# Both expert layers as straight-line programs on five engines, with expert numbers read singly and used as byte offsets into eight weight tiles

**Profile.** The page is one execution under the profiler, slowest core; times in us unless marked ns, Lnnn a source line. Parts: engine busy times, 40 slices in busy tenths (PEclk is TensorE's granted clock), DMA queues, the critical chain, the costliest instruction groups (busy, mean ns, idle before and its releaser), DMA issues.

```text
span 1098.0 us, 26802 instructions
## 1 busy us (share of the span) xinstructions
PE 784.5 (71%) x6974; PEld 613.8 (56%) x6975; DVE 771.3 (70%) x2763; ACT 582.0 (53%) x1068; POOL 559.4 (51%) x526
## 2 busy tenths in 40 slices
PE   2366767727999999993176867666645788888885
PEld 1355656626666666662165756566643566666664
DVE  6788888871788888882257787888764466766665
ACT  3344555300666566651389898889740344444442
POOL 0006766765377777676312255443246255655565
PEclk9677787656999999997579698889875799999999
DMA  9814434114844334431744355450113565333331
GB/s 283 281 40 160 132 125 125 57 50 150 157 86 92 85 84 91 86 74 44 187 115 116 76 119 138 126 136 31 41 42 119 177 174 154 91 93 90 90 82 32
DMA packets 158603, 121.71 MB, mean 111 GB/s; under 512 B 105344, under 2 KB 121614, under 8 KB 158536
## 3 DMA queue, kind: packets, MB, share of 16 engines
q1 hardware_dynamic: 134920, 74.87, 26.3%
q0 software_dynamic: 21024, 41.07, 13.8%
q10 hardware_dynamic: 2592, 5.01, 1.3%
HBM read 61.23 MB, written 47.04 MB: 99 GB/s over the span
## 4 chain that ended last, share of the span: by engine, by line
PE 42%; issue 12%; DVE 11%; POOL 7%; ACT 5%; DMA 4%; ACTq 1%; SPq 1%; DVEq 0%; POOLq 0%
PE ps L955 6%; PE ps L974 6%; PE ps L957 5%; PE ps L956 5%; PE ps L975 5%; PE ps L976 5%; POOL slots L535 5%; PE ps L966 3%; PE ps L1055 2%; DMA xs<-ys 2%; DVE stage L1445 2%; ACT eb L711 1%; PE ps L1045 1%; PE ps L1017 1%; DVE ix L1235 1%
## 5 line engine op out<-in xcount | busy, mean ns | idle before, releaser
L711 ACT ACTIVATE eb<-ps,cw 128x256 f32<-128x256 f32 (+1 forms) x392 | 205.9, 557 | 211.9 <-PE ps L957 192.6
L1407 DVE TENSOR_TENSOR adjF<-eb,adjI 128x512 f16<-128x512 f32 x274 | 191.5, 699 | 36.6 <-ACT adjI L715 28.5
L974 PE MATMUL ps<-wx,adjI 128*128 x1096 | 199.6, 221 | 0.7 <-DVE adjF L1407 0.5
L976 PE MATMUL ps<-wx,adjF 128*128 x1096 | 198.6, 220 | 0.0
L975 PE MATMUL ps<-wx,adjI 128*128 x1096 | 198.5, 220 | 0.0
L1406 DVE CAST adjI<-eb 128x512 f16<-128x512 f32 x235 | 108.5, 462 | 101.2 <-ACT eb L711 98.9
L955 PE MATMUL ps<-rows,wx 128*128 128x256 f16 (+1 forms) x392 | 126.0, 321 | 45.9 <-issue 30.9
L974 PEld LDWEIGHTS ps<-wx,adjI 128*128 128x128 f16 x1096 | 107.4, 98 | 36.3 <-issue 21.9
L956 PE MATMUL ps<-rows,wx 128*128 128x256 f16 (+1 forms) x392 | 125.3, 320 | 0.0
L957 PE MATMUL ps<-rows,wx 128*128 128x256 f16 (+1 forms) x392 | 125.1, 319 | 0.0
L535 POOL DMA_INDIRECT slots<-rows,posi x64 | 66.3, 1035 | 108.4 <-DVE posi L1276 90.1
(11 more groups left out here) (201 smaller groups left out, 1801.6 us busy)
## 6 DMA issues: line engine op xcount, KB each, us to landing
adjI<-in_adj_dram SPq DMA_DIRECT2D x32, 1024.0 KB, 5.6
xs<-ys POOLq DMA_DIRECT2D x32, 256.0 KB, 4.6
adjI<-slots SPq DMA_DIRECT2D x59, 130.0 KB, 2.2
slots<-padr ACTq DMA_DIRECT2D x18, 272.0 KB, 3.3
stage<-in_L_ffn_W_dram SPq DMA_DIRECT2D x3, 1024.0 KB, 9.8
slots<-padr SPq DMA_DIRECT2D x9, 288.0 KB, 2.4
slots<-padr POOLq DMA_DIRECT2D x6, 272.0 KB, 4.1
rows<-slots SPq DMA_TRANSPOSE x98
```

Of the source, the lines that this page charges most:

```text
L711: last = nc.scalar.activation(place(l, hbuf(q), c), place(l, bank(q), c), ACT.Gelu, bias=bias, scale=1.0 / WS)
L974: nc.tensor.matmul(o, hhi[k][:, at:at + P], weight(l, e, own, 1, 0), start=False, stop=False)
L976: last = nc.tensor.matmul(o, hlo[k][:, at:at + P], weight(l, e, own, 1, 0), start=False, stop=(c == 3 and h == g // P - 1))
L1407: nc.vector.tensor_tensor(lo, hbuf(q), hi, ALU.subtract).then_inc(S["lo"], 1)
```

**Old kernel.**

| what | before |
|---|---|
| time, median of 3 runs | 1103.18 us (1101.8 to 1104.04) |
| the profiled execution's own time | 1099.63 us |
| its span | 1098.0 us, 26802 instructions |
| TensorE matmuls busy | 784.5 us (71%) |
| VectorE busy | 771.3 us (70%) |
| ScalarE busy | 582.0 us (53%) |
| GpSimd busy | 559.4 us (51%) |
| chain that ended last | PE 42%, issue 12%, DVE 11%, POOL 7%, ACT 5%, DMA 4% |

**Task.**

```python
    def _L0_ffn_ref(x, Wr, br, ln_g, ln_b, W1, b1, W2, b2):
        ...
        logits = xt @ Wr + br
        probs = jax.nn.softmax(logits, axis=-1)
        top_p, top_idx = jax.lax.top_k(probs, TOP_K)
        weights = top_p / top_p.sum(axis=-1, keepdims=True)
        ...
        xe = xn[None, :, :] * ln_g[:, None, :] + ln_b[:, None, :]
        h = jax.nn.gelu(jnp.einsum('end,edh->enh', xe, W1) + b1[:, None, :], approximate=False)
        y = jnp.einsum('enh,ehd->end', h, W2) + b2[:, None, :]
        ...
        out = (weights[:, :, None] * sel).sum(axis=1)
    ...
    def _L1_ffn_ref(x, Wg, bg, W1, b1, W2, b2):
        B, S, D, E, H, K = (4, 2048, 128, 8, 256, 2)
        gate_scores = x @ Wg + bg
        _, idx = jax.lax.top_k(gate_scores, K)
        ...
        h = jax.nn.gelu(jnp.einsum('td,edh->teh', xf, W1) + b1[None], approximate=False)
        y = jnp.einsum('teh,ehd->ted', h, W2) + b2[None]
        out = jnp.einsum('ted,te->td', y, mf)
    ...
    x = x + _L0_gnn_ref(_layernorm(x, axis=-1), adj, L0_gnn_W_msg, L0_gnn_W_upd, L0_gnn_bias)
    x = x + _L0_ffn_ref(_layernorm(x, axis=-1), L0_ffn_Wr, L0_ffn_br, L0_ffn_ln_g, L0_ffn_ln_b, L0_ffn_W1, L0_ffn_b1, L0_ffn_W2, L0_ffn_b2)
    x = x + _L1_gnn_ref(_layernorm(x, axis=-1), adj, L1_gnn_W, L1_gnn_a)
    x = x + _L1_ffn_ref(_layernorm(x, axis=-1), L1_ffn_Wg, L1_ffn_bg, L1_ffn_W1, L1_ffn_b1, L1_ffn_W2, L1_ffn_b2)
```

**Modification.**

- The loops (`Fori`) over the groups are gone on all five engines, in both layers; every group is written out, with its table offset a constant.
- The table has six columns a group instead of four. For layer 1 the two new ones hold the expert numbers of the pair times 256, the bytes of one expert's 128 float16 columns. TensorE loads one number at a time, two groups ahead, between the second and the third matmul of a chunk of `up`.
- Layer 1's weights lie in eight tiles (`wy`), one for each of first or second weights, chunk, and high or low half; the byte offset is added to a tile's start. The two chunks of an expert are converted in separate calls.
- The matmuls of the second bias move from the start of `down` into the last bank of the next group's `up`, and the first matmul of `down` clears the bank.
- ScalarE's program keeps two numbers a load and the arithmetic on them.

```diff
...
@@ -118,7 +119,8 @@
         wS = sb("wS", [P, P])
         off = sb("off", [P, 1])
 
-        wx = [[sb(f"wx{l}_{f}", [P, 2 * E * HID[l]], F16) for f in range(2)] for l in range(2)]
+        wx = [sb(f"wx0_{f}", [P, 2 * E * HID[0]], F16) for f in range(2)]
+        wy = [[[sb(f"wy{f}{c}{k}", [P, E * P], F16) for k in range(2)] for c in range(2)] for f in range(2)]
         NC = [h // P for h in HID]
         bx = [packed(f"bx{l}") for l in range(2)]
         gb = packed("gb")
...
@@ -183,7 +184,7 @@
         nth = xn[1][:, 0:P // 2].bitcast(F16)
         done, part_of = xn[0][:, 2 * P:2 * P + PAIRS], xn[0][:, 3 * P:3 * P + PAIRS]
         tq = sb("tq", [P, 8])
-        tab = [sb("tab", [1, 4 * QN], I32)] * 2
+        tab = [sb("tab", [1, 6 * QN], I32)] * 2
 
 
         xg = [rows[0][:, k * 2 * GS[0]:(k + 1) * 2 * GS[0]] for k in range(4)]
@@ -232,7 +233,7 @@
 
         def held(l, w):
 
-            return rows[w] if l == 0 else wx[0][w][:, 0:TP * ROWS[1]]
+            return rows[w] if l == 0 else wx[w][:, 0:TP * ROWS[1]]
 
         def xrow(w, t, n=1):
 
@@ -294,24 +295,26 @@
 
             return bank(4 + (q not in (0, 3, 4)))
 
-        def weight_parts(l, e):
+        def weight_parts(l, e, c):
 
             hw = HID[0] if l == 0 else P
             for f in range(2):
-                src = stage[:, bass.ds(e * hw + 4096 * f, hw)]
-                factor = g64[:, bass.ds(e, 1)] if l == 0 and f == 0 else WS
-                yield src, factor, [wx[l][f][:, bass.ds(e * (2 * hw) + k * hw, hw)] for k in range(2)]
+                if l == 0:
+                    src, factor = stage[:, bass.ds(e * hw + 4096 * f, hw)], g64[:, bass.ds(e, 1)] if f == 0 else WS
+                    yield src, factor, [wx[f][:, bass.ds(e * (2 * hw) + k * hw, hw)] for k in range(2)]
+                else:
+                    yield stage[:, bass.ds(e * (2 * P) + c * P + 4096 * f, P)], WS, [wy[f][c][k][:, bass.ds(e * P, P)] for k in range(2)]
 
         def weight(l, e, c, f, k, n=P):
 
             if l == 0:
-                return wx[0][f][:, bass.ds(e * (2 * HID[0]) + k * HID[0] + c * P, n)]
-            return wx[1][f][:, bass.ds(e * (4 * P) + (2 * c + k) * P, n)]
+                return wx[f][:, bass.ds(e * (2 * HID[0]) + k * HID[0] + c * P, n)]
+            return wy[f][c][k][:, :].bitcast(U8)[:, bass.ds(e, 2 * P)].bitcast(F16)
 
         def chosen(eng, l, n, regs):
 
             own = regs[0:(1 + l)]
-            eng.load(own, tab[l][0:1, bass.ds(n * 4 + 1, 1 + l)])
+            eng.load(own, tab[l][0:1, bass.ds(n * 6 + 1, 1 + l)])
             return [eng.snap(r, min_val=0, max_val=E - 1 - l) + s for s, r in enumerate(own)]
 
         def chunks(l, m, es):
...
@@ -369,21 +372,12 @@
             body(NP - 1, NP - 2, 0)
             body(None, NP - 1, 1)
 
-        def groups(eng, l, body, chain=None, steps=0, beside=None, lead=0):
-
-            for n in range(5 + 4 * lead):
+        def groups(l, body, beside=None):
+
+            for n in range(NQS[l] - 1):
+                if beside and n % 4 == 1 and 5 <= n < 5 + 4 * E:
+                    beside((n - 5) // 4)
                 body(n, n % 4)
-            turns = (NQS[l] - 7) // 4
-            with eng.Fori(1 + lead, 1 + turns) as i:
-                if chain:
-                    chain.enter(i, 1, steps)
-                if beside:
-                    beside(i - 1)
-                for d in range(4):
-                    body(4 * i + 1 + d, (1 + d) % 4)
-            if chain:
-                chain.leave(turns)
-            body(NQS[l] - 2, (NQS[l] - 2) % 4)
 
         def hbuf(q):
 
...
@@ -444,7 +438,7 @@
 
                 S = M[l]
                 wait_alone(sp, (S[f"sc{k}"], 16 * (GS[l] // P) * rounds(n, k)))
-                at = sp.value_load(tab[l][0:1, bass.ds(n * 4, 1)], min_val=0, max_val=NE[l] * CAP)
+                at = sp.value_load(tab[l][0:1, bass.ds(n * 6, 1)], min_val=0, max_val=NE[l] * CAP)
                 sp.dma_start(v3(idg[l][k], WIDE[l]), slots[l][bass.ds(at, GS[l]), D:D + WIDE[l]].rearrange("(h p) r -> p h r", p=P)
                              ).then_inc(S[f"mt{k}"], 16)
 
@@ -458,20 +452,13 @@
                 fetch_ids(l, 1, 1)
 
             def fetch_others(l):
-                nq, first = NQS[l], (4, 24)[l]
-                for n in range(4, first):
-                    if n == PAD1:
+                nq = NQS[l]
+                for n in range(4, nq):
+                    if l == 1 and n == PAD1:
                         sp.wait_ge(R[1]["pad1"], 16 * (PAD2 - PAD1))
                     for block in range(3):
-                        if n == PAD2 + block * BLOCK:
+                        if l == 1 and n == PAD2 + block * BLOCK:
                             sp.wait_ge(R[1][f"pad{2 + block}"], 16 * BLOCK)
-                    fetch(l, n, n % 4)
-                    fetch_ids(l, n - 2, (n - 2) % 4)
-                with sp.Fori(first // 4, nq // 4) as i:
-                    for k in range(4):
-                        fetch(l, 4 * i + k, k)
-                        fetch_ids(l, 4 * i + k - 2, (k + 2) % 4)
-                for n in range(nq // 4 * 4, nq):
                     fetch(l, n, n % 4)
                     fetch_ids(l, n - 2, (n - 2) % 4)
                 fetch_ids(l, nq - 2, (nq - 2) % 4)
@@ -573,10 +560,7 @@
                         None, bounds_check=(K * TOK, TOK)[l] - 1, oob_is_err=False).then_inc(S[f"sc{k}"], 16)
 
             pairs_by_two(pool, body_a)
-            with pool.Fori(0, NQS[0] // 4) as i:
-                for k in range(4):
-                    put_back(0, 4 * i + k, k)
-            for n in range(NQS[0] // 4 * 4, NQS[0]):
+            for n in range(NQS[0]):
                 put_back(0, n, n % 4)
             for k in range(4):
                 pool.wait_ge(M[0][f"sc{k}"], 16 * (GS[0] // P) * len(range(k, NQS[0], 4)))
...
@@ -725,8 +706,7 @@
                         pad_dma(act, 1, PAD2 + n).then_inc(R[1][f"pad{2 + n // BLOCK}"], 16)
                     hidden(n + 1, (k4 + 1) % 4)
 
-                groups(act, l, body, beside=(lambda e: (weights_hi(1, 2 * e), weights_hi(1, 2 * e + 1))) if l == 0 else None,
-                       lead=(0, 4)[l])
+                groups(l, body, (lambda e: (weights_hi(1, e, 0), weights_hi(1, e, 1))) if l == 0 else None)
 
             experts(0)
 
@@ -882,7 +862,7 @@
                 pe.wait_ge(s_c2, 16)
                 nc.tensor.matmul(route_bank(l)[:, 0:2 * ne], nth[0:ne, :], sums[l][0:ne, :], start=True, stop=True).then_inc(R[l]["cum"], 1)
                 pe.wait_ge(R[l]["row"], 1)
-                for k in range(4):
+                for k in range(4 + 2 * l):
                     last = nc.tensor.transpose(route_bank(l)[0:1, k * QN:(k + 1) * QN], tq[0:QN, k:k + 1], idf[0:QN, 0:QN])
                 last.then_inc(R[l]["turned"], 1)
 
@@ -942,18 +922,20 @@
 
                 g = GS[l]
 
-                def up(n, k4, m, es):
+                def up(n, k4, m, es, beside=None):
                     q = (BANKS[l] * k4 + m) % 4
                     if m == 0:
                         pe.wait_ge(S[f"ld{k4}"], rounds(n, k4) * 16 + 16)
                     wait(pe, S["gelu"], BANKS[l] * n + m - 3)
                     if l == 0 and m == 0:
                         wait(pe, S["hi"], n)
-                    for c, e, own in chunks(l, m, es):
+                    for i, (c, e, own) in enumerate(chunks(l, m, es)):
                         wh, wl = weight(l, e, own, 0, 0), weight(l, e, own, 0, 1)
                         o = place(l, bank(q), c)
                         nc.tensor.matmul(o, wh, xg[k4][:, 0:g], start=True, stop=False)
                         nc.tensor.matmul(o, wh, xg[k4][:, g:2 * g], start=False, stop=False)
+                        if beside:
+                            beside(m, i)
                         last = nc.tensor.matmul(o, wl, xg[k4][:, 0:g], start=False, stop=True)
                     last.then_inc(S["up"], 1)
 
@@ -961,9 +943,6 @@
                     k = k4 % 2
                     if m == 0:
                         wait(pe, S["yr"], n - 1)
-                        for s, e in enumerate(es):
-                            b2 = b2w[l][:, bass.ds(e * D, D)].rearrange("p (o d) -> p o d", o=1).to_broadcast([33, g // P, D])
-                            nc.tensor.matmul(v3(bank(4 + k)[:, 0:g], D), ones33[:, :], b2, start=(s == 0), stop=False)
                     pe.wait_ge(S["lo"], BANKS[l] * n + m + 1)
                     if l == 0 and m == 0:
                         pe.wait_ge(S["hi"], n + 1)
@@ -971,7 +950,7 @@
                         for h in range(g // P):
                             at = c * g + h * P
                             o = bank(4 + k)[:, h * D:(h + 1) * D]
-                            nc.tensor.matmul(o, hhi[k][:, at:at + P], weight(l, e, own, 1, 0), start=False, stop=False)
+                            nc.tensor.matmul(o, hhi[k][:, at:at + P], weight(l, e, own, 1, 0), start=(m == 0 and own == 0 and h == 0), stop=False)
```

(102 more changed lines are left out.)

**After the run.** The kernel now needs 2.5% less time.

The changed kernel takes 1074.85 us (median of 6 runs, 1069.11 to 1081.29) against 1103.12 us before, measured on the same chip: a ratio of 0.975, 95% interval 0.9721 to 0.9779, which is 28 us faster. The prediction was 1056 us with a range of 1036 to 1082 us. The profiled execution of the changed kernel was the longest of its six (1081.29 us); that of the kernel before was near its shortest (1099.63 us), so the two traces differ by less than the medians do.

The account below looks back on a forecast made before the run. TensorE was taken to set the pace in both expert layers; 36 us (layer 1 idle) + 6 (refill, bias gap) + 8 (layer 0) - 5 (next limits) made 45 to 50 us saved, so 1056 us, range 1036 to 1082.

Parts of the forecast that it names:

- TensorE sets the pace of layer 1, and 0.62 us a group of visible idle time, 36 us in all, goes: Layer 1: TensorE's idle time before each group's first L955 matmul, 0.62 us a group over 59 groups, goes: 36 us.
- That is the sequencer of TensorE: TensorE's idle time, 1.90 us at a loop turn, 0.30 us at other groups, is its sequencer loading expert numbers and turning the loop.
- The expert number serves as an offset without arithmetic: TensorE's expert layers: the loaded expert number is used as an offset without arithmetic; no separate size given.
- Another 0.1 us a group, 6 us, from the refill of the pipeline and the gap before the bias matmuls: Layer 1: refill of the matmul pipeline and the gap before the bias matmuls add an estimated 0.1 us a group, 6 us.
- Loads in the midst of matmuls are hidden: TensorE: each expert number is loaded two groups ahead in the midst of matmuls; no cost was counted for it.
- Layer 0 gives 8 us: Layer 0: an estimated 0.2 us a group saved, 8 us, mostly hidden in overlapping matmul records.
- Next limits at 3.1 to 3.2 us a group, from VectorE and GpSimd, 5 us off: Layer 1: VectorE (2.63 us a group) and GpSimd (2.9 us) limit the gain; 5 us off, also for two more transposes and table columns.
- The rival that the long programs starve TensorE: Fetching long programs starves TensorE 0.8 us a group in layer 1, 0.2 us in layer 0: near 1112 us; chance of slower 0.11.

**Why the prediction had the way and the range, and the sum was too large.**

The measured gain is 28 us, and **the loops are its main cause: with nothing but the group loops written out on all five engines the kernel took 1071.44 us against 1103.17, a ratio of 0.9717 (0.9689 to 0.9746)**. All that the change does besides, the single loads two groups ahead, the byte offsets and the moved bias matmuls, adds nothing to it: the whole change, run again beside it on the same chip, stands at 1076.79 us and 0.9779 (0.9742 to 0.9815), equal or about 5 us slower, and in the traces layer 1 takes 201.9 us with the loops alone written out and 208.1 to 211.0 us with the whole change, where 2 to 3.5 us of the difference lie in the layer's first three groups, which ran at a mean granted clock of 0.84 against 0.58 to 0.65.

The prediction's steps, one by one:

- *TensorE sets the pace of layer 1, and 0.62 us a group of visible idle time, 36 us in all, goes.* Right. By the starts of the matmuls the gaps ahead of a group's `up` fell from 41.9 to 2.2 us. The loop's turn was the larger price at one place: about 1.7 us at each of 13 turns, 0.47 us at the other groups. Most of the difference is no branch: at a turn TensorE loaded two pairs of numbers (0.53 us each) in place of one, beside a branch of 0.21 us.
- *That is the sequencer of TensorE.* Half right. With TensorE's loops alone written out the kernel took 1080.64 us, 22 of the 32 us (interval 14 to 26). The rest comes from the loops of other engines: in that kernel TensorE waited up to 2.0 us for rows that the sync engine fetched, and layer 1 was as fast as with all loops written out for as long as the sync engine and ScalarE had theirs written out too (62.0 and 61.6 us for groups 4 to 21), and 12.8 us slower behind.
- *The expert number serves as an offset without arithmetic.* It did not come so. Summed from the first to the last matmul of layer 1, the register instructions in TensorE's queue took 62.2 us before, 45.4 us with the loops alone written out, and 41.2 us in the changed kernel; the loads of numbers took 41.1, 32.4 and 39.7 us. The byte offsets saved 4 us of the queue's time and the single loads took 7 us of it, so that the queue had no less to do than with the loops alone written out.
- *Another 0.1 us a group, 6 us, from the refill of the pipeline and the gap before the bias matmuls.* The refill came: the gaps ahead of `up` gave 39.7 us in place of 36. The bias was wrong in sign, and the largest miss. The bias matmuls have 33 rows, all others 128, and each change of rows costs TensorE 0.10 us on the way in and out. Before, the two of a group stood together, two changes a group; in layer 1 the change puts each between 128-row matmuls, four changes. The gaps around them rose from 13.3 to 26.6 us. With 128-row tiles for the bias the gaps vanished, and layer 0 alone became 8.3 us shorter.
- *Loads in the midst of matmuls are hidden.* This was the unspoken base of the sum, and it failed. A load of one number takes 0.30 us (median, 0.81 at most), and TensorE's stream stands behind it. In the changed kernel it hardly shows (3 us of gaps between the second and third matmul of `up`); with 128-row bias matmuls 23.5 us of gaps appeared where numbers are loaded, and 25.5 us with one table load less on the sync engine besides. Without TensorE's loads (the numbers of a layer's first four groups then serve all its groups) that last kernel fell from 1064.68 to 1050.19 us, 14.5 us. So the loads show once the gaps around the bias are gone; that these gaps had given the queue the time for them is the reading that fits, and was not shown apart.
- *Layer 0 gives 8 us.* It gave 3.6 to 4.2 us (227.8 to 223.6 or 224.2), just what its gaps ahead of `up` had held (4.2 us). The 8 us that the bias matmuls cost there stayed.
- *Next limits at 3.1 to 3.2 us a group, from VectorE and GpSimd, 5 us off.* Limits were there, but others: TensorE's own gaps held the changed kernel's fastest groups at 3.29 us, and close behind stood the sync engine's own work on a group, 3.19 us at its closest. With one of its two table loads left out the kernel took 1070.51 us (ratio 0.9697) in place of 1076.79 (0.9779, on another chip). In the layer's middle TensorE waited for VectorE for more than 0.5 us only in the kernel without TensorE's loads, at groups of 2.87 to 3.1 us, and there for 2.5 us in 140; no wait of TensorE for GpSimd showed.

In sum, 39.7 us gained ahead of `up` in layer 1; 13.3 us given back around the bias; about 8 us given back in small gaps elsewhere in the stream (at the loads, at the start of `down`), which leaves the 18.4 us between 229.4 and 211.0; layer 0 adds 4.2 us. The remaining 5 or 6 us of the medians' difference are not in these layers' matmuls in the profiled executions: the changed kernel's was its longest of six, and its second profile has 2.9 us less in layer 1 and 3.3 us less in the attention layer.

The rival that the long programs starve TensorE did not come true: the instruction queues moved twice the bytes, and layer 1 still went from 229.4 to 201.9 us with the loops written out. The Trainium skill, Runtime: NRT & Kernel Launch, section Instruction fetch mechanics, says that prefetch is sequential and that a taken branch out of the window forces a fetch before execution goes on. In the trace of the kernel before there is little room for such a stall on TensorE: its branch back took 0.21 us against 0.08 us for the branch that left the loop, and the next instruction started 0.06 us behind it.

**What to carry to other kernels.**

Look at a loop's turn on every engine that hands work to the one that sets the pace: here the loops, their turns and the arithmetic on their counters together, cost 32 us, some 10 of them not on TensorE. Look also at what the turn makes the engine do twice, as here the load of the running group's numbers. Then count gaps by the distance between starts and not by idle time, since overlapping records hid 0.1 us at each change from 128 to 33 rows: keep small bias matmuls together, or give them full height. A register load placed between matmuls is not free because it is early; find the place where the engine has a gap anyway. Loading for several groups at once might cost less, since a second register took 0.23 us where a first took 0.30; it was not tried.

**What the runs showed of the hardware.**

- A matmul of 33 rows between matmuls of 128 rows has a gap of 0.10 us before it and one of 0.10 us behind it (0.13 us on average in layer 1, with the loads of numbers and the first groups at the lower clock counted in); filled up with zeros to 128 rows it streams at 0.107 us for 256 columns with no gap. The Trainium skill, TensorEngine Tiling (Array Packing), section Key Properties, says that changing the tiling mode drains TensorE; these gaps agree with it, if 33 rows are a mode of their own, which the runs do not show by themselves.
- A load from SBUF into one register of TensorE took 0.30 us (median), into two 0.53 us, and matmuls behind it in the program wait for it: 25.5 us of gaps in 59 groups of two loads, 0.22 us a load, once the bias matmuls had 128 rows. The Trainium skill, Runtime: NRT & Kernel Launch, section Instruction fetch mechanics, gives about 0.2 us a register for the `TENSOR_LOAD` with which the runtime fills registers from HBM; the second register's 0.23 us from SBUF is close to it, a first one costs more here.
- On the sync engine the issue of one transposing fetch took 1.21 us, against 0.38 us for the plain one, and at times 1.5 to 2.6 us. With two table loads of 0.27 us and the register work this fills 3.19 us a group, close behind TensorE's 3.29.
- TensorE's branch at the end of a loop took 0.21 us when it went back and 0.08 us when it left the loop.
